# Scores and maxima of a fused attention kernel issued as 64-column halves of the array

**Profiler page.** The page is one execution under the profiler, slowest core; times in us unless marked ns, Lnnn a source line. Parts: engine busy times, 40 slices in busy tenths (PEclk is TensorE's granted clock), DMA queues, the critical chain, the costliest instruction groups (busy, mean ns, idle before and its releaser), DMA issues.

```text
span 289.0 us, 3697 instructions; the slowest of 8 cores (281.1 to 289.0 us)
## 1 busy us (share of the span) xinstructions
PE 265.6 (92%) x1395; PEld 120.8 (42%) x1395; DVE 172.0 (60%) x263; ACT 122.2 (42%) x242; POOL 104.3 (36%) x58
## 2 busy tenths in 40 slices
PE   5496999989999999999999999999999789878896
PEld 1383754511222322123222524335468648635553
DVE  0125669836645498752887157998865463656254
ACT  1014353363534645346433258545354337334421
POOL 0000220110199971999109879900000500600523
PEclk9655999966999999999999999999999999999999
DMA  5999695993000100001993000000000000000001
GB/s 137 239 320 332 192 321 120 247 304 87 1 0 1 28 2 0 0 2 25 324 324 107 1 0 0 2 1 0 3 0 0 2 0 2 0 0 0 2 1 36
DMA packets 10562, 22.88 MB, mean 79 GB/s; under 512 B 2644, under 2 KB 6492, under 8 KB 9904
## 3 DMA queue, kind: packets, MB, share of 16 engines
q1 hardware_dynamic: 10544, 22.64, 27.1%
HBM read 19.98 MB, written 0.26 MB: 70 GB/s over the span
## 4 chain that ended last, share of the span: by engine, by line
PE 78%; DMA 7%; SPq 5%; ACT 4%; DVE 3%; issue 1%; DVEq 0%; ACTq 0%
PE v_bank L1449 14%; PE s_bank L1428 11%; PE m_bank L1403 9%; PE s_bank L1434 8%; PE v_bank L1463 5%; DMA shared<-in_wq 5%; PE m_bank L1711 3%; DMA q_shift<-lows 2%; PE w_bank L1494 2%; PE w_bank L1483 1%; PE s_bank L1354 1%; PE m_bank L1331 1%; SPq L630 1%; PE m_bank L1616 1%; PE w_bank L1354 1%; PE w_bank L1638 1%
## 5 line engine op out<-in xcount | busy, mean ns | idle before, releaser
L1002 DVE TENSOR_REDUCE maxes<-m_bank 128x1 f32<-128x801 f32 (+1 forms) x64 | 62.5, 987 | 39.1 <-PE m_bank L1403 38.9
L685 POOL TENSOR_TENSOR shared<-shared 128x1024 f32<-128x1024 f32 (+1 forms) x27 | 64.9, 2402 | 46.2 <-ACT shared L803 43.7
L803 ACT ACTIVATE shared<-s_bank 128x512 f32<-128x512 f32 (+1 forms) x78 | 45.6, 597 | 63.4 <-PE s_bank L1434 63.3
L1428 PE MATMUL s_bank<-q_both,keys 128*128 128x512 f16 (+1 forms) x104 | 41.7, 401 | 2.0 <-ACT shared L803 0.8
L1449 PE MATMUL v_bank<-shared,kv_area 128*64 128x512 f32 (+1 forms) x156 | 43.0, 630 | 0.0
L1434 PE MATMUL s_bank<-q_shift,keys 65*128 65x512 f16 (+1 forms) x104 | 41.0, 394 | 0.7 <-ACT q_shift L774 0.7
L1403 PE MATMUL m_bank<-keys,q_hi 64*128 64x512 f16 (+2 forms) x128 | 33.0, 348 | 0.2 <-DVE maxes L1002 0.2
L1428 PEld LDWEIGHTS s_bank<-q_both,keys 128*128 128x128 f16 (+1 forms) x104 | 10.2, 98 | 53.2 <-ACT shared L803 35.0
L695 POOL TENSOR_TENSOR x_res<-x_res,turned_area 128x256 f32<-128x256 f32 x4 | 3.3, 836 | 71.6 <-DVE queries_area L200 71.6
L568 POOL TENSOR_TENSOR kv_area<-rope 128x832 f32<-128x832 f32 x3 | 6.9, 2293 | 42.4 <-DVE rope L980 42.4
L1063 DVE TENSOR_TENSOR shared<-shared 128x512 f32<-128x512 f32 (+1 forms) x24 | 20.1, 836 | 3.4 <-ACT shared L805 2.0
(11 more groups left out here) (303 smaller groups left out, 373.0 us busy)
## 6 DMA issues: line engine op xcount, KB each, us to landing
wo<-in_wo SPq DMA_DIRECT2D x2, 2048.0 KB, 9.4
shared<-in_wq SPq DMA_DIRECT2D x4, 512.0 KB, 14.5
rope<-in_w SPq DMA_DIRECT2D x2, 1024.0 KB, 8.6
rope<-in_experts SPq DMA_DIRECT2D x1, 2048.0 KB, 15.8
shared<-in_wkc SPq DMA_DIRECT2D x4, 384.0 KB, 8.4
rope<-in_ctx SPq DMA_DIRECT2D x4, 384.0 KB
q_both<-q_hi SPq DMA_DIRECT2D x4, 256.0 KB, 5.0
rope<-in_turns SPq DMA_DIRECT2D x1, 832.0 KB, 9.3
```

The costliest lines, as they stand in the source:

```text
L685: pool.tensor_tensor(sums[b % 2][0:rows(k), :, :], sums[b % 2][0:rows(k), :, :], probs[k % RING][0:rows(k), :, :], ALU.add).then_inc(sum_a ...
L803: act.activation(probs[k % RING][0:rows(t), half, :], s_bank[u % 2][0:rows(t), :], ACT.Exp).then_inc(exp_done, 1)
L1002: dve.tensor_reduce(maxes[:, g, part:part + 1], m_bank[k][:, 0:end - first], AX.X, ALU.max).then_inc(max_taken, 1)
L1428: pe.matmul(out, k_both[b][:, tile_keys], unit_queries(q_both[:, b, :, :], b, u), start=True, stop=False)
```

**Timings so far.**

| what | value |
|---|---|
| time, median of 3 runs | 292.3 us (287.24 to 294.37) |
| profiled execution, slowest core (spans 281.1 to 289.0) | 289.0 us |
| TensorE busy | 265.6 us, 92% |
| VectorE, ScalarE, GpSimd busy | 172.0, 122.2, 104.3 us |
| score products (L1428, L1434), each | 401 ns, 394 ns, x104 |
| maximum products (L1403) | 348 ns, x128 |
| value products, 512 and 256 columns (L1449, L1463) | 630 ns x156, 398 ns x104 |
| reduction of a maximum on VectorE (L1002) | 987 ns, x64 |
| addition of probabilities on GpSimd (L685), on VectorE in the last batch (L1063) | 2402 ns x27, 836 ns x24 |
| chain that ended last | TensorE 78% |

**Task.**

```python
def _L0_xattn_ref(hidden_q, kv_c, Wq, w_kc_q, w_kc_kv, W_qr, W_kr, Wo):
    ...
    q_hk = (hidden_q @ Wq.T).reshape(b, s, H, K)
    q_big = jnp.einsum('bshk,hkq->bshq', q_hk, w_kc_q)
    ...
    kv_rope = kv_c * cos[None] + _rotate_half(kv_c) * sin[None]
    q_r = jnp.einsum('bshq,hqr->bhsr', q_big, W_qr)
    k_r = jnp.einsum('bld,hdr->bhlr', kv_rope, W_kr)
    scores = jnp.einsum('bhsr,bhlr->bhsl', q_r, k_r)
    attn = jax.nn.softmax(scores, axis=-1)
    ctx_c = jnp.einsum('bhsl,bld->bhsd', attn, kv_rope)
    ctx_lat = jnp.einsum('bhsd,hkd->bshk', ctx_c, w_kc_kv)
    out = ctx_lat.reshape(b, s, H * K) @ Wo.T
    return out
...
x = x + _L0_xattn_ref(_layernorm(x, axis=-1), ctx_512, ...)
```

**Patch.** For batches 1 to 3 a maximum is computed by two products with 64 stationary columns each, which write the lower and the upper 64 rows of the bank; they use all 128 rows (high and low keys, with the queries that stand twice in `q_both`) where before one product with 128 stationary columns used 64 rows. In all batches the score and shift products of the full key tiles are issued as two halves of 64 keys; the last tile, of 65 keys, stays whole. Maxima of batch 0 are as before. Maxima of later batches wait for the placed queries.

```diff
--- before.py
+++ after.py
@@ -1397,11 +1397,20 @@
                 if MAXES * n + i >= 2:
 
                     pe.wait_ge(max_taken, MAXES * n + i - 1)
-                k_rows = k_one[n] if r == 0 else k_both[n]
+                if n > 0 and i == 0:
+
+                    pe.wait_ge(query_placed, 16 * 6)
                 for col in range(0, end - first, BANK):
                     w = min(BANK, end - first - col)
+                    keys_at = slice(first + col, first + col + w)
+                    if n > 0:
+
+                        for c in range(2):
+                            last = pe.matmul(m_bank[k][both_rows(c), col:col + w], q_both[:, n, HH * r + 2 * pair + c, :], k_both[n][:, keys_at], start=True, stop=True)
+                        continue
+                    k_rows = k_one[n] if r == 0 else k_both[n]
                     last = pe.matmul(m_bank[k][:, col:col + w], q_hi[both_rows(r), n, 2 * pair:2 * pair + 2, :].rearrange("p h s -> p (h s)"),
-                                     k_rows[both_rows(r), first + col:first + col + w], start=True, stop=True)
+                                     k_rows[both_rows(r), keys_at], start=True, stop=True)
                 last.then_inc(max_ready, 1)
 
             def shift_rows(n):
@@ -1425,14 +1434,17 @@
                     pe.wait_ge(query_placed, 16 * 6)
                     pe.wait_ge(keys_copied, 2)
                     pe.wait_ge(job_copied, JOBS)
-                pe.matmul(out, k_both[b][:, tile_keys], unit_queries(q_both[:, b, :, :], b, u), start=True, stop=False)
+                parts = [(out[both_rows(c), :], slice(P * t + DC * c, P * t + DC * c + DC)) for c in range(2)] if rows(t) == P else [(out, tile_keys)]
+                for part, keys_at in parts:
+                    pe.matmul(part, k_both[b][:, keys_at], unit_queries(q_both[:, b, :, :], b, u), start=True, stop=False)
                 if u == 0:
 
                     pe.wait_ge(shift_copied, b + 1)
 
                     pe.wait_ge(consts_in, 16 * B)
-                pe.matmul(out, k_one[b][0:DC + 1, tile_keys], unit_queries(q_shift[0:DC + 1, b, :, :], b, u),
-                          start=False, stop=True).then_inc(score_ready, 1)
+                for part, keys_at in parts:
+                    last = pe.matmul(part, k_one[b][0:DC + 1, keys_at], unit_queries(q_shift[0:DC + 1, b, :, :], b, u), start=False, stop=True)
+                last.then_inc(score_ready, 1)
 
             def values(b, t):
```

**Effect.** Run time went down by 3.0%.

The kernel went from 290.57 us to 279.76 us, medians of 6 runs each (278.41 to 281.6 after). The ratio is 0.970, 95% interval 0.966 to 0.975: faster. Programs on eight cores run in a slower state in some executions, with a lower granted clock on some cores, so the medians here are over all executions while every ratio compares only fast ones (before the change the three of 287.24 to 288.84 us, after it all six, which makes a gain of some 8.5 us). The 292.3 us that the kernel before took by its first three runs became 290.57 with three more.

A forecast was written before the change was run, and what follows sets the result against it. TensorE was taken to bound the softmax batches; 18 us of pauses in three batches plus 5 us in the last, less 8 us held back, gave about 15 us off 292.3 us: 277.5 us, range 270 to 286.

The forecast's parts named there:

- TensorE sets the pace before: Softmax batches of the kernel before: TensorE sets the pace, and ScalarE and VectorE wait for it.
- Halved f16 products cost what whole ones cost: Halved f16 products of 512 columns: column halves run side by side, costing the 0.21 us of whole ones.
- The way to a slower kernel: If f16 halves do not overlap, scores and maxima cost about 57 us more, ending near 350 us; slower by over 2%: 0.06.
- The pause at each change of shape: TensorE in softmax batches: about 0.11 us goes at each end of a score or maximum, 0.16 us after values.
- 6.0 us a batch, 18 in three: Pauses removed around scores, maxima and values: 6.0 us in a batch, 18 us in three batches.
- VectorE and GpSimd hold back 8 us of it: VectorE's nearly filled units and GpSimd's nearly back-to-back additions: 8 us taken off the gross 23 us.
- 5 us in the last batch: Last batch: some 20 value groups at 0.27 us each save 5 us.
- The forecast gain of 15 us: Whole kernel: gross 23 us of removed pauses, less 8 us taken off, leaves a gain of about 15 us.

**Why the prediction was right, and which sizes were off.**

The kernel went from 290.57 to 279.76 us mainly because TensorE no longer pauses between neighbouring products that use the array in different shapes. In the kernel before, a unit of score, shift product, maximum and values took 1.98 us from start to start, and with all of them as more than 64 rows by 64 columns it takes 1.64 us. With the maxima issued as 64 by 64 pieces instead, in the same number and order of instructions, the pauses beside them came back (0.32 us instead of 0.22 for the shift product ahead of them, 0.46 instead of 0.34 for the maximum) and on a core at full clock the saving fell from 11.7 to 4.1 us. Scores halved alone saved 4.6 us, maxima alone 3.2, both together 11.7. The Trainium skill says in "TensorEngine Tiling (Array Packing)", Key Properties, that changing the tiling mode, and not just the tile, drains TensorE; the traces agree, with some 0.10 us for a change of shape, of rows as well as of columns.

- **TensorE sets the pace before.** Right: it idled 0.25 us in the 36.5 us of batch 1, and with VectorE's reductions cut short in the kernel before nothing became faster (cores at full clock 282.7 us against 283.1).
- **Halved f16 products cost what whole ones cost.** Right: 0.22 us for two halves of 512 columns, 0.21 to 0.22 for a whole one. The way to a slower kernel, near 350 us with halves one after the other, did not come about.
- **The pause at each change of shape, 0.11 us at scores and maxima and 0.16 at values.** Right within 0.01 us: 0.10, 0.10 and 0.15, the last made of 0.05 ahead of the values and 0.10 behind.
- **6.0 us a batch, 18 in three.** Too large. At full clock the three batches gained 4.9, 3.7 and 2.7 us; with VectorE's reductions cut short they gained 4.9, 5.2 and 4.0, that is 14.1. The sum had priced 49 pauses at 0.11 and 0.16 us. In batch 1 they measured 0.09 to 0.10 and 0.15, and a few stay, as the last tile of 65 keys stays whole and its values, ahead of the transposes, still take 1.01 us.
- **VectorE and GpSimd hold back 8 us of it.** Right in kind, too large in size: 2.8 us in batches 1 and 2, which came back when VectorE reduced only 256 columns of each maximum, and 3.1 us in the last batch (below). The chain of the changed kernel on its slowest core runs through VectorE for nearly 19 us of batch 1, where before it ran through TensorE:

```profile
93.49 3.37 DVE rope L980
96.86 1.80 DVE maxes L1002 x2
98.66 1.49 DVE shared L1049
...
109.78 1.67 DVE w_bank L1020
111.45 0.85 DVE maxes L1002
...
112.34 0.53 PE m_bank L1409 x4
```

- **5 us in the last batch.** This is the step that missed. The stretch from shift to projection did give 2.4 us, but the next one lost 2.0 at full clock. VectorE adds the last probabilities one after the other and in between inverts and normalises the batch before; ScalarE copies the first half of the last batch's values out only after that, and TensorE waits for the copy. Timeline of all engines on a core at full clock:

```profile
178.82 1.75 DVE L1020 RECIPROCAL w_bank<-w_bank 128x256 f32<-128x256 f32 x1
...
179.39 0.39 PE L1446 MATMUL s_bank<-q_shift,keys 65*64 65x512 f16 x2
...
181.08 0.67 DVE L1031 TENSOR_TENSOR mixed<-shared,w_bank 128x512 f32<-128x512 f32 x1
...
181.84 0.38 ACT L783 ACTIVATE shared<-v_bank 128x256 f32<-128x256 f32 x1 [2.75 <-DVE mixed L1031]
...
182.37 1.08 PE L1475 MATMUL v_bank<-shared,kv_area 128*64 128x256 f32 x8 [2.60 <-ACT shared L783]
```

  With these additions halved the stretch took 19.14 us instead of 22.23 and the kernel 273.13 us. Even so the two stretches of the last batch gave 3.5 us and not 5.

- **The clock was not in the sum.** On the slowest core TensorE waited 2.57 us at the same place, and the granted clock fell to 0.50, that is 1.2 GHz, from 188 to 192 us (first line the timeline of TensorE, second line the stretch):

```profile
187.24 1.97 PE L1475 MATMUL v_bank<-shared,kv_area 128*64 128x256 f32 x8 [2.57 <-ACT shared L783]
...
188.00:192.00 4.00, 4.00 (x18) 2.13 (x16) 1.81 (x4) 0.17 (x2) 0.00 (x0) 0.50 0.00 0
```

  Eight value parts took 1.73 us from start to start instead of 0.88, and the stretch took 25.05 us instead of 22.23. Five of the eight cores lost 1.6 to 2.9 us so; before the change TensorE did not wait there and the clock was 1.00, and with the additions halved the stretch took 19.14 us on all eight. The clock moved the other way in batch 0: there the slowest core of the kernel before had 0.86 and took 33.55 us, the slowest after the change 0.93 and 25.99 us. So on the slowest cores too the five stretches together gained 11.5 us. Their whole profiles differ by 9.3 us only (289.0 to 279.7), because the first stretch began 2.3 us later; on the eight cores it began at 57.6 to 61.2 us before and at 59.4 to 63.6 after. Whether the change has a part in that is open: the same start lay at 57.9 to 60.8 us in the changed kernel with the short last additions.

The forecast gain of 15 us was 23 us of pauses less 8 us held back. On a core at full clock the stretches gained 11.7 us: some 17.6 us of pauses (worked out from the best length of each stretch in any of the runs) less some 5.9 us held back. Both terms were too large, and their errors partly cancel; that is luck. Between the medians the gain is 10.8 us, by the ratio of 0.970 some 8.5 us; the forecast, 277.5 us from 292.3 us, meant a ratio of 0.949. The nearness of the forecast time, 2.3 us from the measured one, overstates how well the gain was known.

**What to carry to other kernels.**

Look for alternating array shapes in TensorE's stream: a product that takes 0.10 us longer ahead of one kind of neighbour than ahead of its own kind pays for the change and not for its work. Give all products of the stream one shape, in rows and in columns; here two steps that each aligned only some of them saved 4.6 and 3.2 us, where both together saved 11.7. Then ask which engine is next: here batch 1 stopped at 32.8 us for VectorE where it took 31.3 with VectorE relieved, and halving VectorE's last additions brought the kernel from 279.76 to 273.13 us.

**What the runs showed that was not expected.**

VectorE and GpSimd got in each other's way once the batches were shorter. Timeline of VectorE on the slowest core after the change, in batch 2, with the maximum that TensorE could issue only afterwards:

```profile
130.71 3.26 DVE L1049 TENSOR_TENSOR shared<-shared 128x1024 f32<-128x1024 f32 x1
...
134.92 0.53 PE L1409 MATMUL m_bank<-keys,q_both 128*64 128x512 f16 x4 [1.78 <-DVE maxes L1002]
```

and GpSimd's additions that were under way:

```profile
118.05 14.84 POOL L685 TENSOR_TENSOR shared<-shared 128x1024 f32<-128x1024 f32 x6
```

They end at 132.89 us, and the addition of VectorE, 1.22 us when alone, ends 1.08 us after that, having taken 3.26. TensorE idled 1.78 us for a maximum right behind it. In the kernel before, GpSimd was done at 138.47 us and the same addition began at 139.87. The page "SBUF — State Buffer" of the Trainium skill, under "SBUF: two separate sides", describes an exclusive lock between a GpSimd instruction that reads SBUF and a VectorE instruction with two SBUF inputs, where the later one waits for the whole of the earlier; this trace agrees. Of the nine additions this one took 2.0 us more, two in batch 1 took 1.57 us instead of 1.22, and the rest stayed: 2.7 us in all.

An idle time of 2.6 us did not lower every core's clock: in the same run one core kept 1.00 behind 2.60 us and another went to 0.50 behind 2.57 us.
